# A graph network layer pair: ScalarE's register loads take 16 addresses instead of 8

### What does this kernel compute?

```python
h = jnp.maximum(_layernorm(x, axis=-1), 0.0)          # x: 12500 nodes x 96
def _egnn_conv(x, src, dst, edge_attr, W_msg, W_edge, W_root, b):
    msg = x[src] @ W_msg + edge_attr @ W_edge         # 400000 edges, edge_attr 32 wide
    agg = jax.ops.segment_max(msg, dst, num_segments=x.shape[0])
    agg = jnp.where(jnp.isneginf(agg), 0.0, agg)
    return agg + x @ W_root + b
c1 = jax.nn.leaky_relu(_egnn_conv(h, src, dst, edge_attr, W1_msg, W1_edge, W1_root, b1))
c2 = jax.nn.leaky_relu(_egnn_conv(c1, src, dst, edge_attr, W2_msg, W2_edge, W2_root, b2))
out = x + c2
```

### What does the change do?

The batch size becomes an argument of `pick`: VectorE keeps 8, ScalarE gets 16. Both still have two batches loaded or loading ahead of the copies.

```diff
-LOADED = 8
+DVE_LOADED, ACT_LOADED = 8, 16
...
-        def pick(engine, copy, c, word, which):
+        def pick(engine, copy, c, word, which, size):
...
             def loaded(h, at):
-                addresses = [engine.alloc_register(f"address{next(serial)}") for _ in range(LOADED)]
-                engine.load(addresses, picks_by_column[0:1, c, 2 * word + h, at:at + LOADED])
+                addresses = [engine.alloc_register(f"address{next(serial)}") for _ in range(size)]
+                engine.load(addresses, picks_by_column[0:1, c, 2 * word + h, at:at + size])
                 return [engine.snap(a, donate=True, min_val=feat_at, max_val=feat_at + 4 * (N - 1),
                                     guaranteed_mod_val=0, out_of_modulus=4) for a in addresses]
 
-            batches = [(h, at) for h in which for at in range(0, P, LOADED)]
+            batches = [(h, at) for h in which for at in range(0, P, size)]
             ready = [loaded(*batches[0]), loaded(*batches[1])]
...
-                            pick(act, act.copy, c, ACT_WORD, halves(ph.tg[c], ACT_WORD)).then_inc(ph.picked_by_act, 1)
+                            pick(act, act.copy, c, ACT_WORD, halves(ph.tg[c], ACT_WORD), ACT_LOADED).then_inc(ph.picked_by_act, 1)
...
-                                pick(dve, dve.tensor_copy, c, DVE_WORD, which).then_inc(ph.picked_by_dve, 1)
+                                pick(dve, dve.tensor_copy, c, DVE_WORD, which, DVE_LOADED).then_inc(ph.picked_by_dve, 1)
```

### What does the profiler show before the change?

How to read it: one execution, slowest core, us unless ns; L and a number is a source line. 1 busy time by engine, 2 the same in 40 slices (tenths; PEclk the granted TensorE clock), 3 DMA queues, 4 the chain that set the end, 5 groups by cost and what they waited for, 6 DMA issues and landing times.

```text
span 7653.8 us, 161620 instructions
## 1 busy us (share of the span) xinstructions
PE 3921.9 (51%) x13784; PEld 2617.8 (34%) x13784; DVE 4732.5 (62%) x33336; ACT 6430.7 (84%) x64118; POOL 5481.9 (72%) x5807
## 2 busy tenths in 40 slices
PE   5555555555555555555644454544445444445454
PEld 4333333333333333333532232323223232323233
DVE  6767666676666766667446655555555555555553
ACT  5888888989889899898388888888888888888880
POOL 5777777777777777777577777776767767676776
PEclk9776767666777677667666666666666666666665
DMA  3333333333333333333233333333333333333333
GB/s 114 100 93 101 93 100 98 94 99 91 100 99 93 100 92 100 100 91 102 80 83 101 100 100 94 98 93 93 96 90 98 91 98 90 99 90 98 90 99 102
DMA packets 436789, 735.12 MB, mean 96 GB/s; under 512 B 266256, under 2 KB 279140, under 8 KB 403508
## 3 DMA queue, kind: packets, MB, share of 16 engines
q1 hardware_dynamic: 241528, 423.22, 17.2%
q0 software_dynamic: 184224, 283.34, 16.8%
q10 hardware_dynamic: 9756, 17.95, 0.7%
HBM read 402.02 MB, written 322.05 MB: 95 GB/s over the span
## 4 chain that ended last, share of the span: by engine, by line
ACT 63%; issue 12%; ACTq 10%; DVE 6%; POOL 4%; PE 2%; DVEq 1%; DMA 1%; POOLq 0%; SPq 0%
ACT pick_t L285 61%; ACTq L276 10%; DVE pick_t L285 3%; POOL node_in L479 2%; DVE run L1036 2%; POOL rows L447 2%; ACT attr_t L774 1%; DVEq L276 1%; DVE hot L1010 1%; PE bank L608 1%; PE bank L524 1%; ACT attr_t L776 0%; PE bank L611 0%; ACT attr_t L777 0%; PE bank L618 0%
## 5 line engine op out<-in xcount | busy, mean ns | idle before, releaser
L285 ACT COPY pick_t<-feat_t 96x1 f32 x62976 | 6108.3, 187 | 688.2 <-issue 592.2
L447 POOL DMA_INDIRECT rows<-msg_table,ids x5553 | 5251.3, 946 | 1995.0 <-issue 1683.5
L608 PE MATMUL bank<-w_blocks,attr_t 128*128 128x384 f32 (+1 forms) x3500 | 1840.2, 616 | 2045.1 <-DVE run L1036 1696.1
L285 DVE COPY pick_t<-feat_t 96x1 f32 x26240 | 1865.5, 141 | 1457.7 <-issue 1452.8
L1036 DVE SCALAR_TENSOR_TENSOR run<-run,pen,bank 128x96 f32<-128x96 f32 x6250 | 1965.3, 314 | 1009.0 <-PE bank L618 525.7
L608 PEld LDWEIGHTS bank<-w_blocks,attr_t 128*128 128x128 f32 (+1 forms) x3500 | 817.3, 255 | 2609.3 <-DVE run L1036 1873.5
L611 PE MATMUL bank<-rows,ident 128*128 128x384 f32 (+1 forms) x3008 | 1420.9, 561 | 0.0
L611 PEld LDWEIGHTS bank<-rows,ident 128*128 128x128 f32 x3008 | 739.0, 246 | 612.5 <-issue 386.6
L569 PE MATMUL spare_bank<-hot 128*125 128x100 bf16 x3125 | 362.9, 308 | 978.3 <-DVE hot L1010 978.3
L569 PEld LDWEIGHTS spare_bank<-hot 128*125 128x125 bf16 x3125 | 342.5, 228 | 1022.4 <-DVE hot L1010 1022.4
L618 PE MATMUL bank<-w_msg,pick_t 96*128 96x96 f32 x1394 | 350.6, 353 | 519.8 <-ACT pick_t L285 519.7
(11 more groups left out here) (98 smaller groups left out, 941.3 us busy)
## 6 DMA issues: line engine op xcount, KB each, us to landing
run_rows<-run SPq DMA_DIRECT2D x248, 1200.0 KB, 4.8
attr<-in_edge_attr SPq DMA_DIRECT2D x250, 400.0 KB, 4.6
rows<-msg_table,ids POOLq DMA_INDIRECT x5553, 2.5
msg_table<-msg_out ACTq DMA_DIRECT2D x40, 234.4 KB
out<-msg_out ACTq DMA_DIRECT2D x20, 234.4 KB
rows<-in_x SPq DMA_DIRECT2D x20, 210.0 KB
msg_out<-in_x SPq DMA_DIRECT2D x20, 210.0 KB
ids<-in_src SPq DMA_DIRECT2D x250, 12.5 KB
```

The source lines that it names most:

```text
L285: ins = copy(pick_t[:, c, to:to + 1], feat_bytes[:, bass.ds(address - feat_at, 4)].bitcast(F32))
L447: pool.indirect_dma_start(out=rows[:, c, t * D:(t + 1) * D], out_offset=None, in_=table, in_offset=bass.IndirectOffsetOnAxis(ap=ids[:, c, ...
L608: pe.matmul(to, attr_t[0:n * DE, c, g * P:(g + 1) * P], w_blocks[layer][0:n * DE, 0:n * D], start=True, stop=False)
```

### How fast was the old version?

| | |
|---|---|
| time, median of 3 runs | 7647.86 us (7641.12 to 7651.68) |
| profiled execution, own time | 7655.53 us |
| its span in the profile | 7653.8 us |
| ScalarE (ACT) busy | 6430.7 us, 84% |
| GpSimd (POOL) busy | 5481.9 us, 72% |
| VectorE (DVE) busy | 4732.5 us, 62% |
| TensorE (PE) busy | 3921.9 us, 51% |

### What happened to the run time?

Run time went up by 3.8%.

The changed kernel takes 7931.48 us against 7644.49 us beside it on the same chip: 1.0375 times the time of before (95% interval 1.0362 to 1.0388), or 287 us more. The forecast was 7520 us.

The account below looks back on a forecast made before the run. The prediction took ScalarE to bound the kernel where the change acts: 80 us off for load stalls and 70 us for idle time, 20 us taken back by GpSimd, so 7648 - 130 = 7518 us, given as 7520, range 7400 to 7900.

Parts of the forecast that it names:

- That ScalarE bounds the kernel: Where the change acts, ScalarE bounds: the last-ending chain of waits lies 61% in its copies, 10% in its register loads.
- That a load of 16 lasts about as long as one of 8: ScalarE's register loads: the assumption, measured by nothing there, on which the 80 us saving from halving 7872 loads rests.
- That each load leaves a stall of 0.02 us, and 3936 fewer give 80 us back: ScalarE's copy batches: queued copies hide most of a load's 0.543 us, leaving about 0.02 us; 3936 fewer loads save 80 us.
- That 70 of the 592 us that ScalarE sat idle go with the fewer loads: ScalarE's idle time ahead of copies, no releaser named, often beside slow loads at a chunk's start: 70 of 592 us go.
- The way to the other side: ScalarE's loads cost partly per register; 110 ns more, stalled 3936 times, costs 433 us, giving about 7950 us; slower: chance 0.42.

### Why was the prediction wrong?

7520 us were forecast, 128 us less than before; the kernel took 7931 us, 287 us more.

**The main cause.** A pick is the 256 copies that ScalarE makes for one chunk, and there are 246 picks. The change keeps 32 registers loaded ahead of a pick's copies where 16 were. A load takes about 60 ns a register (308 ns for 4, 543 ns for 8, 1020 ns for 16) and holds ScalarE's queue: no copy behind it starts before it has ended. So loads and copies overlap less. At the start of a pick 16 registers more are loaded with no copy of the pick beneath them, by estimate 16 x 60 ns x 246 = 235 us, and the idle time ahead of the first copies grew by 247 us. At its end 16 copies more run with no load beside them: from the end of the last load to the last copy 353 us passed before in all picks, and 729 us after, while the stretch from a pick's first load to the end of its last one hardly changed (6635 and 6583 us in all). These are two views of one loss, seen from the copies and from the loads, and do not add up. With the long loads kept and only one load ahead, which puts 16 registers ahead again, the kernel took 1.0063 times the time of before instead of 1.0375; that is about 239 us back. With the short loads of 8 kept and four of them ahead, it took 1.0430 times. The number ahead makes the loss, with either size of load.

**That ScalarE bounds the kernel** was right. The lost time stands in ScalarE's queue: idle time ahead of its copies 688.2 us before, 970.6 us after, a difference of 282 us in a span that grew by 280 us. TensorE, waiting for the picks, and GpSimd, waiting for TensorE (297 to 604 us), only pass it on.

**That a load of 16 lasts about as long as one of 8** was the step that failed. The prediction said that nothing measured it and yet built its forecast on it. It lasts 1020 ns, not 543. With that the sum also lacked a term: it had none for the 16 further registers kept ahead in each pick, which is where the 287 us went. Halving the number of loads therefore saved 3936 times the fixed part of about 70 ns, and nothing of the 60 ns a register. The Trainium skill, in "Runtime: NRT & Kernel Launch", section "Instruction fetch mechanics", puts a register load at about 200 ns for each register, even in bulk; the page speaks of loads from HBM. This case's loads read SBUF and agree that the cost goes by the register, at 60 ns. In "DMA: Bandwidth & Descriptors", section "Latency and other measured facts", the Trainium skill gives a floor of about 600 ns for a `tensor_load`; the runs here show 308 ns for four registers, and the measurement decides.

**That each load leaves a stall of 0.02 us, and 3936 fewer give 80 us back**: the size of the stall was right for the kernel before (0.016 us), but it does not stay when the load grows. It is 0.067 us after, so 16 copies took 1.55 us with their load where they had taken 1.52 us with two. Nothing was gained; from the first copy of a pick to its last, all picks together took 62 us more (6574 and 6636 us).

**That 70 of the 592 us that ScalarE sat idle go with the fewer loads** was wrong as well. It grew to 809 us instead. Of the 688 us of idle time ahead of the copies in all, 559 us lie beside the few slow loads of a chunk, and these are slow by the register too. In the kernel before, the 762 loads during which packets of the 1200 KB store of `run` start take 1280 ns in the mean, the others 547 ns; after, 439 such loads take 2449 ns and the others 1022 ns. The excess is 559 us before and 626 us after, so the slow loads' own added length is 67 us; the idle time beside them grew more, from 559 to 789 us, as many of them are among the first loads of a pick, where no copies cover them. That the store slows them is what this coincidence suggests; no kernel without the store was run.

**The way to the other side** was the prediction's rival: the load is partly paid per register, and as the queued copies hide no more than before, every further nanosecond stalls the engine once for each of the 3936 loads. It named the right price, a cost per register, and gave 7950 us, near the 7931 us measured. Its sum was right by luck. It took 110 ns more for a load of 16, where 477 were measured, and 3936 stalls of 477 ns would be 1877 us. That every nanosecond stalls failed because a batch of 16 leaves ten copies in the queue when its load begins, where a batch of 8 leaves six; ten copies at 92.5 ns cover 0.93 us of the 1.02 us. So the steady part of a pick loses some 0.03 us for 16 copies, and the main loss lies where copies and loads do not run beside each other: at the two ends of a pick.

**Why the start alone is not the cause.** With only the first two loads of a pick at 16 and the rest at 8, the first copies waited as long as in the changed kernel (432 us in all), and the kernel took only 1.0044 times the time of before: the pick goes back to 16 registers ahead, and the surplus of queued copies makes up for most of the wait. With the first two at 8 and the rest at 16, the wait was cut to 232 us, and the kernel still took 1.0422 times. The wait can be moved within the pick; it is lost as long as 32 registers are kept ahead to the end. The last 32 copies then run with no load beside them, where before it was the last 16. That end of the picks parts the kernels with loads of 8 and 16: it was 718 to 729 us in the three that took 1.0375 to 1.0430 times, and 353 us or less in those that took up to 1.0063 times. Loads of 4 have the short end too (171 us) and took 1.1156 times for another reason, the fixed cost of so many loads.

**What the second load ahead was good for**: nothing that the runs show. With loads of 8 and one ahead the kernel took 0.9946 times the time of before (0.9930 to 0.9963). As a load holds the queue, only the copies already waiting in the engine's queue run beneath it, and they are there with one load ahead as with two.

**What stays open.** With 16 registers ahead in loads of 16, 0.63% (48 us) are left. The longer steady stall (0.067 us for 0.016) would be enough for it, and no run varied it alone. Nor is it known why loads of 8, four ahead, lost 0.55% more than the change, though their steady stall is the short one.

### What carries over to other kernels?

Ask of a load into registers whether it blocks its queue, and what it costs per register, before you count on fewer and larger ones; two sizes in one trace give both parts. If it blocks, loading further ahead hides nothing: only copies already issued cover it, and each register kept ahead is paid once at every entry of such a loop, as its load runs with no copy beneath it at the start and its copy with no load beside it at the end. Choose the batch so that its queued copies just outlast its load, and keep as few batches ahead as the code allows: here 4 addresses were far too few (1.1156 times), 8 with one load ahead were the best of the forms run, and each form with loads of 16 was slower than before.

### What did the runs show of the hardware?

- A register load from SBUF on ScalarE took 308, 543 and 1020 ns for 4, 8 and 16 registers, about 60 ns a register and 70 ns beside. It holds the queue, and the first copy behind it starts some 40 ns after its end, in none of the eight traces earlier than 41 ns.
- Between the end of a load and the start of the next, ScalarE's queue took 125 ns for four copies and 219 ns for eight while it was not held up, that is about 24 ns a copy, where the engine starts a copy every 92.5 ns.
- Copies of 96x1 start every 92.5 ns on ScalarE though each is shown with 187 ns.
- Of 16 copies ahead of a load, ten had not yet started when the load began, and the load began 24 ns after the sixth had. That fits a queue of about ten waiting copies; no run varied it.
- Loads of 8 during which packets of the large store start took 1280 ns in the mean against 547 ns for the rest, and those of 16 took 2449 ns against 1022 ns.
